# Row maxima of an attention block turned on VectorE and placed by GpSimd, four heads at a time

## The chip, the cores and the metric

The kernel runs on the 8 cores of one Trainium2 chip, one sequence of the batch to each core, with no traffic between the cores. The metric is the device time of the slowest core in microseconds (us). Before the change it is 644.92 us (median of 3 runs, 644.74 to 645.19).

A core has five engines that run in parallel and meet at semaphores: TensorE (PE, the matrix products; PEld is its loading of the stationary operand), VectorE (DVE), ScalarE (ACT), GpSimd (POOL) and SyncE (SP, which here issues the DMAs). Matrix products are written to PSUM, which has eight banks of 512 fp32 columns per partition. POOL cannot be used on PSUM in this program; it works between tiles of SBUF.

## The reference, cut to what matters

```python
x = x + 0.5 * ffn(layernorm(x), ...)       # first cell network
x = x + attention(layernorm(x), ...)       # 16 heads of 64, causal
x = x + 0.5 * ffn(layernorm(x), ...)       # second, the same weights

def ffn(inputs, ...):                      # inputs: 512 tokens x 128 a core
    nodes = {-1: inputs}
    for c in range(6):                     # six cells, each takes earlier nodes
        q, k, v = (ew[c, n] * (node @ We[e] + be[e]) for n, (node, e) in ...)
        nodes[c] = act_w[c] * mha(q, k, v, Wq[c], Wk[c], Wv[c], Wo[c]) + q
    return layernorm(nodes[5]) * ln_g + ln_b

def mha(q, k, v, ...):                     # 8 heads of 16
    scores = einsum('bqhd,bkhd->bhqk', qh, kh) / sqrt(16)
    attn = softmax(scores)                 # exp(scores - row maximum) / row sum
    return einsum('bhqk,bkhd->bqhd', attn, vh) ... @ wo
```

Wq and Wk are drawn 64 times larger than usual, so that the scores are large and the row maximum has to be subtracted accurately. Each of the two cell networks has 6 cells x 8 heads x 512 x 512 scores.

## The kernel before, in words

The program is `ffn1`, `attention`, `ffn2`, one after the other. The change touches only the function `ffn`, which is used twice.

**Stages, slots, positions.** A stage `t` is one block of 128 query tokens (RB) of one cell, with all 8 heads; a cell has R = 4 stages and a network STAGES = 24. A slot `n` is two heads of a stage (HU = 2), so a stage has SLOTS = 4 slots and a network N = 96. An item is one head of a slot: item 2n + k. A group is four heads (GROUP = 4), that is two slots. Each engine has its own list of work, written out by a loop over positions `p`; at position p, TensorE computes the scores of slot p, and the slots that entered earlier are carried further by fixed lags (TURN_LAG, EXP_LAG). The table of `schedule` hangs the jobs of a stage (`tokens`, `heads`, `node`, `q`, `k`, `v`) on thirds of positions that are counted from the last `mix` of the stage. Each engine runs its list in order, so a waiting instruction holds all behind it.

**The way of one slot before the change.**
1. `scores` (L378): one matmul per head gives scores [128 tokens x 512 keys] in one of SCORE_BANKS = 2 banks; it waits until the item two before has been reduced.
2. `maxima` on VectorE (L598): the negated row maximum of each item, read from PSUM, to `neg_max`.
3. `split` on POOL (L716, L720): the maximum as two bf16 parts, `neg_parts`.
4. `turn` on TensorE (L386), TURN_LAG = 2 positions later: a matmul against the identity turns the parts into rows, `neg_rows`, in the bank `neg`.
5. `place_neg` on ScalarE (L523): the rows are copied to partitions 96 and up of `queries`, repeated over the two heads.
6. `shifted` (L398), EXP_LAG = 3 positions later: the scores once more, now transposed (keys on partitions), with the maxima subtracted by the rows that were placed (`keys` has ones there for the right head). Four matmuls per head into one of two `shifted` banks.
7. `exp` on ScalarE (L515), then after each group `mix` (L411): 16 products of 32 columns with fp32 values, four heads side by side in the partitions of one bank. ScalarE copies it (`mixed_out`, L530), TensorE turns it (`tokens`, L421), VectorE divides by the row sums (L607, L610).
8. Once for a stage: `heads` (L428), `node` (L435, L437) and then `q` (L441) for the stage four later, which needs this node. The new queries are taken by ScalarE (L545), split in three bf16 parts by VectorE (L616) and POOL (L730, L733), and brought to their six places in `queries` by six DMAs of SyncE (L802). `scores` of the first slot of that later stage waits until all six have landed (`q_placed`). Once for a cell the same is done with `k` (L446, six DMAs), and `v` (L452).

## Time and profile before

| | before |
|---|---|
| median of 3 runs | 644.92 us |
| profiled execution, span of the slowest core | 642.0 us (core 4; the others 638.9 to 641.8) |
| PE busy | 556.3 us, 87% of the span |
| ACT busy | 453.8 us, 71% |
| DVE busy | 416.3 us, 65% |
| POOL busy | 195.5 us, 30% |
| granted TensorE clock, mean over the span | 0.951 to 0.964 of full speed |

The times of the trace come from one profiled execution, the slowest core of it. Its own time is given as the span, 642.0 us from the first instruction to the last; the median of the timed runs is 2.9 us longer, since a timed run also takes in what lies around the instructions. A row of a timeline gives start, duration, engine, line of the kernel, operation, output<-input, shapes and count. Consecutive matmuls overlap in the pipeline, so the distance from start to start says what one costs, not its duration. The two cell networks take about 26 to 262 us and 389 us to the end; the attention lies between.

### The profile page before, as it was taken

The numbers are of one execution on the slowest core, as the hardware profiler recorded it, in microseconds if no ns is written. First come the engines' busy times: TensorE is split into PE (matmuls) and PEld (weight loads), VectorE is DVE, ScalarE is ACT, GpSimd is POOL, SyncE is SP. The second block draws the span as 40 slices with busy tenths as digits, with TensorE's granted clock in tenths as the row PEclk, the third lists the DMA queues.
The fourth block names the chain that finished last, engine by engine and source line by source line (L and its number), as shares of the span: only waits on it lengthen the run. The fifth ranks groups of instructions, "written<-read, shape, count | busy, mean of one in ns | idle before, by whom it ended". The sixth has DMA issues, their size and how long they took to land. (4 is left out here: it accounts for less than half of the span.)

```text
span 642.0 us, 22067 instructions; the slowest of 8 cores (638.9 to 642.0 us)
## 1 busy us (share of the span) xinstructions
PE 556.3 (87%) x6496; PEld 362.7 (57%) x6496; DVE 416.3 (65%) x894; ACT 453.8 (71%) x1047; POOL 195.5 (30%) x557
## 2 busy tenths in 40 slices
PE   4399989999999998388999883499989999999994
PEld 2347656666666666124556551256666666666663
DVE  4257657777767774539878752267667777777763
ACT  3067768888888888345577552178878888888884
POOL 6222232332423221056445100332322324242210
PEclk9999999999999999687999997579999999999997
DMA  2533460221413110011111000430221513131100
GB/s 60 101 87 74 136 182 19 50 54 28 73 24 72 25 28 2 1 47 49 38 45 47 10 2 12 64 73 20 60 38 24 73 23 78 27 73 28 23 11 18
DMA packets 57039, 30.42 MB, mean 47 GB/s; under 512 B 43744, under 2 KB 54112, under 8 KB 56800
## 3 DMA queue, kind: packets, MB, share of 16 engines
q1 hardware_dynamic: 56928, 29.02, 21.5%
q8 instruction: 60, 0.98, 0.7%
q14 instruction: 51, 0.42, 0.3%
HBM read 6.18 MB, written 0.26 MB: 10 GB/s over the span
## 5 line engine op out<-in xcount | busy, mean ns | idle before, releaser
L598 DVE TENSOR_REDUCE ffn_neg_max<-ffn_score 128x1 f32<-128x512 f32 x384 | 256.4, 687 | 110.7 <-PE ffn_score L378 109.9
L515 ACT ACTIVATE ffn_probs<-ffn_shifted 128x512 f32<-128x512 f32 x384 | 228.8, 596 | 19.2 <-PE ffn_shifted L398 12.6
L378 PE MATMUL ffn_score<-keys,queries 96*128 96x512 bf16 x384 | 152.2, 397 | 20.3 <-DMA keys<-ffn_k_parts 20.0
L398 PE MATMUL ffn_shifted<-queries,keys 128*128 128x128 bf16 x1536 | 152.3, 222 | 8.0 <-ACT queries L523 4.4
L398 PEld LDWEIGHTS ffn_shifted<-queries,keys 128*128 128x128 bf16 x1536 | 98.6, 98 | 50.5 <-issue 26.7
L716 POOL TENSOR_TENSOR ffn_neg_parts<-ffn_neg_max,zero 128x2 bf16<-128x2 f32 x192 | 37.5, 196 | 277.4 <-DVE ffn_neg_max L598 277.4
L411 PE MATMUL ffn_mix<-ffn_probs,values 128*32 128x128 f32 x3072 | 104.1, 276 | 2.5 <-ACT ffn_mixed L530 1.2
L411 PEld LDWEIGHTS ffn_mix<-ffn_probs,values 128*32 128x32 f32 x3072 | 79.3, 110 | 14.6 <-issue 8.2
L523 ACT ACTIVATE queries<-ffn_neg 4x256 bf16<-4x256 f32 x192 | 72.4, 377 | 7.1 <-PE ffn_neg L386 2.1
L378 PEld LDWEIGHTS ffn_score<-keys,queries 96*128 96x128 bf16 x384 | 38.2, 100 | 44.8 <-issue 42.1
L720 POOL TENSOR_TENSOR ffn_neg_parts<-ffn_neg_max,ffn_neg_parts 128x2 bf16<-128x2 f32 x192 | 37.4, 195 | 27.9 <-POOL ffn_neg_parts L716 0.6
L386 PEld LDWEIGHTS ffn_neg<-ident_h,ffn_neg_parts 128*4 128x4 bf16 x192 | 15.4, 80 | 51.8 <-issue 51.4
L386 PE MATMUL ffn_neg<-ident_h,ffn_neg_parts 128*4 128x128 bf16 x192 | 42.1, 219 | 0.0
L1245 DVE TENSOR_REDUCE a_neg_max<-a_score 128x2 f32<-128x256 f32 (+3 forms) x32 | 25.6, 822 | 20.0 <-PE a_score L1024 19.7
L530 ACT ACTIVATE ffn_mixed<-ffn_mix 128x128 f32<-128x128 f32 x96 | 26.4, 275 | 15.8 <-PE ffn_mix L411 14.3
L1165 ACT ACTIVATE a_probs<-a_score,a_neg_max 128x128 f32<-128x128 f32 (+3 forms) x64 | 33.1, 533 | 5.1 <-DVE a_neg_max L1245 4.3
L545 ACT ACTIVATE ffn_q_parts<-ffn_project,folded 128x128 bf16<-128x128 f32 x48 | 17.4, 363 | 25.7 <-PE ffn_project L441 25.7
L730 POOL TENSOR_TENSOR ffn_q_parts<-ffn_q_left,zero 128x128 bf16<-128x128 f32 x48 | 20.4, 426 | 44.6 <-DVE ffn_q_left L616 44.1
L610 DVE TENSOR_TENSOR ffn_tok_heads<-ffn_work,ffn_inv_sums 128x64 f32<-128x64 f32 x96 | 21.6, 225 | 17.2 <-DVE ffn_inv_sums L607 16.5
L421 PE MATMUL ffn_work<-ident,ffn_mixed 128*128 128x128 f32 x96 | 27.0, 281 | 4.4 <-DVE ffn_tok_heads L610 2.2
L1020 PE MATMUL a_score<-a_k_rot,a_q_rot 64*128 64x128 f32 (+3 forms) x128 | 24.7, 484 | 6.8 <-ACT a_probs L1165 4.8
L539 ACT ACTIVATE ffn_nodes<-ffn_work,folded 128x128 f32<-128x128 f32 x48 | 17.6, 368 | 16.4 <-PE ffn_work L437 16.4
(135 smaller groups left out, 722.0 us busy)
## 6 DMA issues: line engine op xcount, KB each, us to landing
queries<-ffn_q_parts SPq DMA_DIRECT2D x288, 32.0 KB, 2.1
keys<-ffn_k_parts SPq DMA_DIRECT2D x72, 128.0 KB, 3.9
fold_given<-in_cells SPq DMA_DIRECT2D x6, 513.5 KB, 5.7
aw_weights<-in_attention_weights SPq DMA_DIRECT2D x1, 2048.0 KB, 11.7
a_q_swap<-a_q_raw SPq DMA_DIRECT2D x28, 64.0 KB, 2.0
a_k_swap<-a_k_raw SPq DMA_DIRECT2D x28, 64.0 KB, 2.0
aw_tables<-in_rope SPq DMA_DIRECT2D x1, 512.0 KB, 13.5
x<-in_x SPq DMA_DIRECT2D x1, 256.0 KB, 3.8
```

Of the source, the lines that this page charges most:

```text
L378: pe.matmul(score_bank[:, item % SCORE_BANKS, :], queries[t % R][0:TERM_ROWS, h, q * P:(q + 1) * P], keys[c % 2][0:TERM_ROWS, h, :], start ...
L386: mm = pe.matmul(neg_rows[:, q * P:(q + 1) * P], neg_parts[n % 4][:, q, :, :].rearrange("p a h -> p (a h)"), sh.ident_h[:, :], start=True, ...
L398: mm = pe.matmul(shifted_bank[:, k, at * RB:(at + 1) * RB], keys[t // R % 2][:, h, j * P:(j + 1) * P], queries[t % R][:, h, :], start=True ...
L411: mm = pe.matmul(mix_out[32 * h:32 * h + 32, :], values[c % 2][:, j, GROUP * (g % GROUPS) + h, :], probs[g % CHAIN][:, h, j, :], start=(j ...
L421: mm = pe.transpose(work_bank[:, 0, q * P:(q + 1) * P], mixed[i % 2][:, q * P:(q + 1) * P], sh.ident[:, :])
L515: act.activation(probs[g % CHAIN][:, h, j:j + count, :].rearrange("p j q -> p (j q)"), shifted_bank[:, k, :], ACT.Exp).then_inc(exp_done, 1)
L523: act.activation(queries[t % R][SHIFT_AT:SHIFT_AT + SHIFT_ROWS, s * HU:(s + 1) * HU, :], neg_rows.unsqueeze(1).broadcast_to([SHIFT_ROWS, H ...
L530: act.activation(mixed[g % 2][:, :], mix_out, ACT.Copy).then_inc(mixed_ready, 1)
L598: dve.tensor_reduce(neg_max[n % 4][:, k:k + 1], score_bank[:, item % SCORE_BANKS, :], AX.X, ALU.max, negate=True).then_inc(max_done, 1)
L716: pool.tensor_tensor(out=parts[:, :, 0, :], in0=m[:, :].rearrange("p (q h) -> p q h", q=CS), in1=sh.zero[:, 0:2].rearrange("p (q h) -> p q ...
L720: pool.tensor_tensor(out=parts[:, :, 1, :], in0=m[:, :].rearrange("p (q h) -> p q h", q=CS), in1=parts[:, :, 0, :], op=ALU.subtract).then_ ...
L1165: last = act.activation(probs[par][:, a, P_AT[i]:P_AT[i] + (i + 1) * P], score_pair[(n + g) % 2][:, a, col:col + (i + 1) * P], ACT.Exp, bi ...
```

## The change

Per group of four heads and not per slot, the maxima are split, turned and placed:

- `split` works on [128 x 4] and runs every second position (48 times a network instead of 96).
- `turn` leaves TensorE. VectorE transposes `neg_parts` in four blocks of 32x32 (L584 of the changed kernel), one position after the group's last slot (TURN_LAG = 1).
- `place_neg` leaves ScalarE. POOL copies the 8 rows, repeated over four heads, to `queries` (L721 of the changed kernel).
- EXP_LAG is 4 instead of 3: `shifted`, `exp`, `mix`, and all jobs that are counted from them come one position later.
- The bank `neg` becomes a third score bank: `scores` waits for the item three before.
- Both groups of a stage are mixed into one bank, copied by ScalarE at once ([128 x 256]), turned by two transposes one after the other, and divided by VectorE as eight heads ([128 x 8] and [128 x 128]).

```diff
-SHIFT_ROWS = 2 * HU
+SHIFT_ROWS = 2 * GROUP
-TURN_LAG = 2
-EXP_LAG = 3
+BLOCK = 32
+TURN_LAG = 1
+EXP_LAG = 4
@@ schedule
-            at(3 * position + (TOKENS0_AT if g < GROUPS - 1 else TOKENS_AT), "tokens", GROUPS * t + g)
+        at(3 * position + TOKENS_AT, "tokens", t)
@@ banks
-        SCORE_BANKS = 2
-        score_bank, shifted_bank, mix_bank, neg_bank, project_bank, work_bank = (...)
+        SCORE_BANKS = 3
+        score_bank, shifted_bank, mix_bank, project_bank, work_bank = (...)
+        mix_out = mix_bank[:, 0, 0:GROUPS * RB]
@@ TensorE
-            def turn(n):
-                pe.wait_ge(neg_split, n + 1)
-                wait(pe, neg_placed, n)
-                for q in range(CS):
-                    mm = pe.matmul(neg_rows[:, q * P:(q + 1) * P],
-                                   neg_parts[n % 4][:, q, :, :].rearrange("p a h -> p (a h)"), sh.ident_h[:, :],
-                                   start=True, stop=True)
-                mm.then_inc(neg_turned, 1)
@@ shifted
-                if k == 0:
-                    pe.wait_ge(neg_placed, n + 1)
+                if n % GROUP_SLOTS == 0 and k == 0:
+                    pe.wait_ge(neg_placed, n // GROUP_SLOTS + 1)
@@ ScalarE
-            def place_neg(n):
-                t, s = divmod(n, SLOTS)
-                act.wait_ge(neg_turned, n + 1)
-                wait(act, shifted_ready, 2 * SLOTS * (t - R + 1))
-                act.activation(queries[t % R][SHIFT_AT:SHIFT_AT + SHIFT_ROWS, s * HU:(s + 1) * HU, :],
-                               neg_rows.unsqueeze(1).broadcast_to([SHIFT_ROWS, HU, RB]), ACT.Copy)\
-                    .then_inc(neg_placed, 1)
@@ VectorE
+            def turn(g):
+                dve.wait_ge(neg_split, g + 1)
+                wait(dve, neg_placed, g - 1)
+                for b in range(0, RB, BLOCK):
+                    last = dve.transpose(neg_rows[g % 2][SHIFT_AT:SHIFT_AT + BLOCK, b:b + BLOCK],
+                                         neg_parts[g % 2][b:b + BLOCK, :])
+                last.then_inc(neg_turned, 1)
@@ VectorE, the loop over positions
                 if p < N:
                     maxima(p, 0)
+                if turn_group(p) is not None:
+                    turn(turn_group(p))
@@ POOL
+            def place_neg(g):
+                t, half = divmod(g, GROUPS)
+                pool.wait_ge(neg_turned, g + 1)
+                wait(pool, shifted_ready, 2 * SLOTS * (t - R + 1))
+                pool.wait_ge(res_offset, 1)
+                pool.wait_ge(q_third, issued["q"])
+                pool.wait_ge(k_third, issued["k"])
+                wait(pool, neg_split, g + 1)
+                pool.tensor_copy(queries[t % R][SHIFT_AT:SHIFT_AT + SHIFT_ROWS, half * GROUP:(half + 1) * GROUP, :],
+                                 neg_rows[g % 2][SHIFT_AT:SHIFT_AT + SHIFT_ROWS, :].unsqueeze(1)
+                                 .broadcast_to([SHIFT_ROWS, GROUP, RB])).then_inc(neg_placed, 1)
+                pool.wait_ge(neg_placed, g + 1)
@@ POOL, the loop over positions
-                if p < N:
-                    split(p)
+                if p < N and p % GROUP_SLOTS == GROUP_SLOTS - 1:
+                    split(p // GROUP_SLOTS)
+                if turn_group(p) is not None:
+                    place_neg(turn_group(p))
```

**TensorE, before**, from the position in which a stage issues its `q` product (L441) to the first scores of the next stage (L378 that waits for `ffn1_q_placed2`). The name in brackets is the semaphore waited for.

```order
L441 MATMUL ffn1_project<-ffn1_nodes,folded 128x128 [waits ffn1_k_rest,ffn1_node_ready]
L398 MATMUL ffn1_shifted<-queries1,keys0 128x128 [waits ffn1_exp_done,ffn1_neg_placed]
L398 MATMUL ffn1_shifted<-queries1,keys0 128x128 x3
L378 MATMUL ffn1_score<-keys0,queries1 128x512 [waits ffn1_max_done]
L386 MATMUL ffn1_neg<-ident_h,ffn1_neg_parts1 4x128 [waits ffn1_neg_split,ffn1_neg_placed]
L398 MATMUL ffn1_shifted<-queries1,keys0 128x128 [waits ffn1_exp_done]
L398 MATMUL ffn1_shifted<-queries1,keys0 128x128 x3
L411 MATMUL ffn1_mix<-ffn1_probs5,values0 32x128 [waits ffn1_exp_done,ffn1_v_ready,ffn1_mixed_ready]
L411 MATMUL ffn1_mix<-ffn1_probs5,values0 32x128 x15
L378 MATMUL ffn1_score<-keys0,queries2 128x512 [waits ffn1_q_placed2,ffn1_max_done]
```

The same place in the changed kernel: the `q` product is now L432, `shifted` L392, `mix` L407 and `scores` L382.

```order
L382 MATMUL ffn1_score<-keys0,queries1 128x512 [waits ffn1_q_placed1,ffn1_max_done]
L432 MATMUL ffn1_project<-ffn1_nodes,folded 128x128 [waits ffn1_v_ready,ffn1_node_ready]
L392 MATMUL ffn1_shifted<-queries0,keys0 128x128 [waits ffn1_exp_done,ffn1_neg_placed]
L392 MATMUL ffn1_shifted<-queries0,keys0 128x128 x3
L382 MATMUL ffn1_score<-keys0,queries1 128x512 [waits ffn1_max_done]
L392 MATMUL ffn1_shifted<-queries0,keys0 128x128 [waits ffn1_exp_done]
L392 MATMUL ffn1_shifted<-queries0,keys0 128x128 x3
L407 MATMUL ffn1_mix<-ffn1_probs3,values1 32x128 [waits ffn1_exp_done,ffn1_v_ready]
```

The matmul of the maxima between `scores` and `shifted` is gone, and the `q` product has moved from the last position of a stage's scores to the first position of the next, right behind the scores that wait for the queries of another stage (`q_placed1`).

**VectorE, before**, one stage or so: row maxima (L598), the division of one group (L607, L610), the rest of the queries (L616).

```order
L607 RECIPROCAL ffn1_inv_sums0<-ffn1_work 128x4 [waits ffn1_mix_turned,ffn1_divided]
L610 TENSOR_TENSOR ffn1_tok_heads1<-ffn1_work,ffn1_inv_sums0 128x64 [waits ffn1_sums_inverted,ffn1_heads_turned]
L598 TENSOR_REDUCE ffn1_neg_max3<-ffn1_score 128x1 [waits ffn1_neg_split,ffn1_scores_ready]
L616 SCALAR_TENSOR_TENSOR ffn1_q_left2<-ffn1_project,folded,ffn1_q_parts2 128x128 [waits ffn1_q_first,ffn1_q_third]
L598 TENSOR_REDUCE ffn1_neg_max3<-ffn1_score 128x1 [waits ffn1_scores_ready]
```

The same in the changed kernel, where the maxima are L577, the transposes L584, the division L593 and L596, and the rest of the queries L602.

```order
L584 STREAM_TRANSPOSE ffn1_neg_rows1<-ffn1_neg_parts1 32x32 x3
L602 SCALAR_TENSOR_TENSOR ffn1_q_left3<-ffn1_project,folded,ffn1_q_parts3 128x128 [waits ffn1_q_first,ffn1_q_third]
L577 TENSOR_REDUCE ffn1_neg_max0<-ffn1_score 128x1 [waits ffn1_scores_ready] x3
L593 RECIPROCAL ffn1_inv_sums0<-ffn1_work 128x8 [waits ffn1_mix_turned,ffn1_divided]
L596 TENSOR_TENSOR ffn1_tok_heads0<-ffn1_work,ffn1_inv_sums0 128x128 [waits ffn1_sums_inverted,ffn1_heads_turned]
L577 TENSOR_REDUCE ffn1_neg_max1<-ffn1_score 128x1 [waits ffn1_neg_split,ffn1_scores_ready]
L584 STREAM_TRANSPOSE ffn1_neg_rows0<-ffn1_neg_parts0 32x32 [waits ffn1_neg_split,ffn1_neg_placed]
L584 STREAM_TRANSPOSE ffn1_neg_rows0<-ffn1_neg_parts0 32x32 x3
L577 TENSOR_REDUCE ffn1_neg_max1<-ffn1_score 128x1 [waits ffn1_scores_ready] x3
```

There is one division a stage instead of two, and eight transposes, which wait for POOL's `split` with the next maxima queued behind them.

## Rows read from the trace of the kernel before

**Rows 1.** The page's head and its section 1: busy time and share by engine.
```profile
span 642.0 us, 22067 instructions; the slowest of 8 cores (638.9 to 642.0 us)
PE 556.3 (87%) x6496; PEld 362.7 (57%) x6496; DVE 416.3 (65%) x894; ACT 453.8 (71%) x1047; POOL 195.5 (30%) x557
```

**Rows 2.** Busy time in 30 us of ffn1: all engines; then the row maxima alone.
```profile
120.00:150.00 30.00, 29.71 (x417) 20.00 (x416) 22.24 (x47) 26.54 (x61) 10.91 (x38) 1.00 0.28 54
...
120.00:150.00 30.00, 18.63 (x28) 1.00 0.28 54
```

**Rows 3.** Groups of instructions over the span: busy us, mean ns, idle before.
```profile
L598 DVE TENSOR_REDUCE ffn_neg_max<-ffn_score 128x1 f32<-128x512 f32 x384 | 256.4, 687 | 110.7 <-PE ffn_score L378 109.9
...
L386 PE MATMUL ffn_neg<-ident_h,ffn_neg_parts 128*4 128x128 bf16 x192 | 42.1, 219 | 0.0
...
L730 POOL TENSOR_TENSOR ffn_k_parts<-ffn_k_left,zero 128x512 bf16<-128x512 f32 x12 | 13.9, 1155 | 5.9 <-DVE ffn_k_left L622 5.7 <-issue 0.2
...
L764 POOL MEMSET queries<- 32x1024 bf16 x4 | 3.8, 946 | 0.5
```

**Rows 4.** Timeline of PE, 196 to 202 us: start us, duration us, instruction.
```profile
195.98 0.38 PE L378 MATMUL ffn_score<-keys,queries 96*128 96x512 bf16 x1
196.29 0.22 PE L386 MATMUL ffn_neg<-ident_h,ffn_neg_parts 128*4 128x128 bf16 x1
196.44 0.40 PE L398 MATMUL ffn_shifted<-queries,keys 128*128 128x128 bf16 x4
...
196.79 0.38 PE L378 MATMUL ffn_score<-keys,queries 96*128 96x512 bf16 x1
197.01 0.44 PE L441 MATMUL ffn_project<-ffn_nodes,folded 128*128 128x128 f32 x2
197.42 0.38 PE L398 MATMUL ffn_shifted<-queries,keys 128*128 128x128 bf16 x4
...
200.78 0.38 PE L378 MATMUL ffn_score<-keys,queries 96*128 96x512 bf16 x1
201.30 0.38 PE L398 MATMUL ffn_shifted<-queries,keys 128*128 128x128 bf16 x4
```

**Rows 5.** Timeline of ACT: the copies that place the maxima.
```profile
196.90 0.38 ACT L523 ACTIVATE queries<-ffn_neg 4x256 bf16<-4x256 f32 x1
...
200.78 0.38 ACT L523 ACTIVATE queries<-ffn_neg 4x256 bf16<-4x256 f32 x1
```

**Rows 6.** Timeline of DVE: a division and two maxima; then two small operations.
```profile
201.15 0.17 DVE L607 RECIPROCAL ffn_inv_sums<-ffn_work 128x4 f32<-128x4 f32 x1
...
201.66 1.29 DVE L598 TENSOR_REDUCE ffn_neg_max<-ffn_score 128x1 f32<-128x512 f32 x2
...
31.21 0.15 DVE L192 TENSOR_TENSOR folded<-ffn_work,fold_by_edge 128x3 f32<-128x3 f32 x1
31.28 0.41 DVE L194 TENSOR_TENSOR folded<-fold_given,fold_by_node 128x256 f32<-128x256 f32 x1
```

**Rows 7.** Timeline of POOL: the two instructions of one split.
```profile
201.44 0.20 POOL L716 TENSOR_TENSOR ffn_neg_parts<-ffn_neg_max,zero 128x2 bf16<-128x2 f32 x1 [0.47 <-DVE ffn_neg_max L598]
201.77 0.19 POOL L720 TENSOR_TENSOR ffn_neg_parts<-ffn_neg_max,ffn_neg_parts 128x2 bf16<-128x2 f32 x1
```

**Rows 8.** From scores to placed queries: timelines, then the page's DMA issues (us to landing).
```profile
187.76 0.38 PE L378 MATMUL ffn_score<-keys,queries 96*128 96x512 bf16 x1
...
188.76 0.36 ACT L545 ACTIVATE ffn_q_parts<-ffn_project,folded 128x128 bf16<-128x128 f32 x1
...
154.44 4.09 SPq L802 DMA_DIRECT2D queries<-ffn_q_parts  x6
...
194.03 5.20 SPq L802 DMA_DIRECT2D keys<-ffn_k_parts  x6
...
queries<-ffn_q_parts SPq DMA_DIRECT2D x288, 32.0 KB, 2.1
```

113 lines of the change are left out of this document (56 added, 57 removed).

## The prediction

> **What bounds the kernel now.** Read the page first: PE is busy 87% of the 642.0 us, ACT 71%, DVE 65%, POOL 30% [rows 1]. An average over unlike stages says little, so next comes a table of busy time by stretch. Inside ffn1 PE is busy 29.71 us of 30 at full clock, ACT 26.54, DVE 22.24, POOL 10.91 [rows 2]. The same 30 us hold 28 row maxima, and a stage has 8, so a stage takes 8 / 28 x 30 = 8.57 us; in the timeline of PE I count 8.50 from one stage's scores to the next. TensorE sets the pace of the two networks; ScalarE is close behind it. The groups of instructions show 192 turning matmuls, and 110 us in which VectorE waits for scores [rows 3]: VectorE has room, which the change spends.
>
> The last view is the timeline of PE, read by distances from start to start [rows 4]. Scores at 196.79 are followed by another matmul after 0.22 us. Where the turning matmul stands between, it starts 0.31 after the scores (195.98 to 196.29) and `shifted` 0.15 after that: 0.46 instead of 0.22. One turning matmul costs 0.24 us of PE, not its 219 ns of busy time. Two more gaps: `shifted` starts 0.41 after the q product and, at 201.30, 0.52 after the scores. Both starts are 0.14 us after the end of a copy by ScalarE that places maxima (196.90 + 0.38, 200.78 + 0.38) [rows 5], so they wait for `neg_placed`.
>
> **The change part by part.**
>
> *Removed from TensorE.* Four turning matmuls a stage, 4 x 0.24 = 0.96 us. The two waits on placing are worth 0.52 - 0.22 = 0.30 and 0.41 - 0.22 = 0.19 at most; together 0.48 [rows 4, 5]. With the maxima placed earlier than needed, a stage of TensorE would take 8.50 - 0.96 - 0.48 = 7.06 us.
>
> *Removed from ScalarE.* Four copies of 0.38 us a stage [rows 5] and one of two copies of the mixed heads. ScalarE falls from 26.54 / 30 x 8.5 = 7.5 us a stage to about 5.9 and bounds nothing.
>
> *Added to VectorE.* Today's floor for a stage: two queued maxima take 1.29 us with 0.69 for the second, so the first gives way after 0.60; a lone one takes 0.69 [rows 3, 6]. With a mixture, 8 x 0.63 = 5.0 us. The division takes 0.51 from the reciprocal to the next instruction (201.15 to 201.66) [rows 6]; there is one instead of two, with twice the columns, say 0.58. The rest of the queries is about 0.3. Sum 5.9. The eight transposes of 32x32 are in no row. From below: small operations follow each other after 0.07 us (31.21 to 31.28) [rows 6], so four are 0.3. From above: nothing overlaps, and each takes as long as a whole small operation with some columns, 0.15 to 0.18, say 0.2: four are 0.8. Each turn also waits for the split. A split takes 0.53 us from start to end [rows 7] plus two hand-overs of about 0.1, some 0.7; one maximum (0.69) lies over it, so the wait is 0 to 0.15. Two turns a stage: 0.6 to 1.9 us. VectorE then needs 6.5 to 7.8 us; I take the middle, 7.2. So VectorE meets TensorE's 7.06.
>
> Here a rule of the Trainium skill speaks against the change (VectorE: DVE Perf Modes, "Two Vector instructions with no wait between them"): an instruction whose input or output starts in another block of 32 partitions than the last one's is held until all earlier ones have finished. All four transposes read different blocks, so by that rule the upper end holds. No row here shows an instruction held so. It is the third rival below.
>
> *Added to POOL.* A placing copy of 8 partitions x 512 elements. Nearest rows: a fill of 1024 elements takes 946 ns, a two-input operation of 512 elements 1155 ns [rows 3]. Halving the fill gives about 0.5, so 0.5 to 1.2; I take 0.8, nearer the fill since it has one input. POOL's work for two positions is then split 0.5, copy 0.8, and once a stage the queries, under 1 us, against 3.6 us of time: hidden. What waits for it is `shifted`, two positions (over 3 us) after the turn begins; turn 0.6 + copy 0.8 + hand-overs 0.2 fit. If VectorE lags by its three banks, `shifted` may wait 0.3 us; that costs little, since VectorE goes on.
>
> *EXP_LAG 4.* The q product moves one position later, while the scores that need it stay. Between them lie four positions, one whole stage, instead of five. That makes a loop whose length is a floor for the stage. Scores at 187.76, ScalarE's copy of the queries ends at 189.12, 1.36 later; SyncE starts 0.1 after that; six issues take 4.09, so the last starts 3.50 after the first; it lands 2.1 after its issue [rows 8]. Sum 1.36 + 0.1 + 3.50 + 2.1 = 7.06 us, perhaps 0.1 less with an idle ScalarE. Today it has 5 / 4 x 8.5 = 10.6 us and nobody waits. After the change it is as long as the stage. It is also exposed to the keys: once a cell SyncE issues the six key DMAs for 5.20 us [rows 8], two positions ahead of a q product, and POOL spends 2 x 1.155 us on the key parts [rows 3] between one placing and the next split, for which VectorE's transposes wait with the maxima queued behind. I count 1.0 us lost for each of the 10 key jobs in mid-network (0 to 2).
>
> *Third score bank.* It lets VectorE work through `mix`, the 1 us in which TensorE produces no scores. It costs nothing; without it VectorE's idle times would stay and the 7.2 would not be reached.
>
> *Fill.* One more position at each end of each network with half the engines empty: about 1.5 us each, 3 us for both (0 to 5). In the slower clock at the start of ffn2 it could be a bit more.
>
> *Sum.* Three floors of 7.06, 7.2 and 7.06 us in one stage, on engines that wait for each other in order, don't add up to 7.2. I put 0.3 on top: 7.5. That is 1.0 less than 8.5. 48 stages x 1.0 = 48; less 10 x 1.0 for the keys and 3 for the fill: 35 us gained. The profiled execution would go from 642.0 to 607; the median is 2.9 above it, so 645 - 35 = **610 us**.
>
> **Rivals.**
>
> 1. *TensorE stays the bound.* Transposes at the low end, loop at 6.9, little coupling: a stage of 7.1. 48 x 1.4 = 67, less 5 for keys and fill: 583 to 595, middle 590. For it: VectorE's wait of 110 us. Against: the loop's own 7.06.
>
> 2. *The query loop is the bound* because landing or issue is slower than in the rows chosen: 0.5 us more is a stage of 7.6 to 7.9 and is seen as waits of scores on the DMA of queries. 48 x 0.75 - 13 = 23 gained: 622. For it: it has no slack. Against: six issues in 4.09 is no lucky case, other issues are similar when the parts are ready.
>
> 3. *VectorE is the bound*, transposes held and in full: 7.8 plus 0.1 for coupling, 7.9. 48 x 0.6 = 29, less 13: 16 gained, 629. For it: the rule cited, and in-order waits for the split. Against: only that short operations overlap now.
>
> 4. *The placing is too slow, and the kernel slower.* The loop shifted -> rest of that position and the next one -> maximum -> split -> maximum ahead of the turn -> turn -> copy -> shifted of the group two on spans four positions. Without the copy it is 3.0 + 0.7 + 0.7 + 0.6 + 0.2 = 5.2 us, so the stage passes 8.5 only if the copy on POOL takes over 3.3 us, against 0.5 to 1.2 bounded above. At 4.0 us a stage takes 9.2, 48 x 0.7 = 34 more: 680. For it: eight partitions at 96 and up, with a repeated source, is a form that no row shows. Against: the slowest POOL row of 512 elements is a third of that.
>
> **How the numbers follow.** The forecast (balanced floors, 602 to 618) 0.45; rival 1 0.20; rival 2 0.13; rival 3 0.17; rival 4 0.03; the remaining 0.02 is for gain and loss cancelling within 0.2% of 645, that is 643.6 to 646.2, about what a measurement of this kernel can tell from no change. The range is from 592, half way into rival 1, to 632, beyond rival 3. Faster by over 0.2%: 0.95, within 0.02, slower 0.03.
>
> **What would show each step.** Turning matmul: PE has no instruction of it, and scores are followed by `shifted` after 0.22. Waits on placing: no gap ending 0.14 after a placing copy. VectorE: busy share above 85% between 120 and 240 us, maxima that mostly start without idle time, transposes between 0.07 and 0.2 us apart. Loop: `scores` at the first slot of a stage waits for the DMA of queries, for a few tenths of a us; rival 2 if over half a us in nearly every stage. Keys: one longer stage in four. Placing: a copy of 0.5 to 1.2 us. Forecast wrong if the stage is below 7.2 or above 7.8 us.

## The result: slower by 2.7%, not faster by 5%

| | before | after |
|---|---|---|
| median of 4 runs each, us | 644.95 (644.74 to 645.19) | 662.45 (660.73 to 662.51) |
| span of the profiled execution, us | 642.0 | 661.0 |
| four stages of ffn2 in mid-network, us | 34.70 | 37.93 |

The ratio is 1.0266, with a 95% interval from 1.0244 to 1.0287. The prediction was 610 us, with 592 to 632 as its range: wrong in sign and by 52 us. Medians from here on leave out executions in which the cores of one die ran at a lower clock and longer, so some are 1 to 4 us below those that the expectations quote.

The page of the changed kernel, head and section 1; it answers to [rows 1]:

```profile
span 661.0 us, 20783 instructions; the slowest of 8 cores (652.3 to 661.0 us)
PE 526.7 (80%) x6304; PEld 366.2 (55%) x6304; DVE 479.0 (72%) x1182; ACT 361.6 (55%) x807; POOL 218.0 (33%) x463
```

The work moved as the change says: ScalarE lost 92 us of busy time, TensorE 30, VectorE gained 63. But no engine is busy for more than 80%, and TensorE, 87% before, is less busy in a longer span. It waits. Groups of instructions of the changed kernel (busy us, mean ns | idle time ahead, and what ended it), which answer to [rows 3]:

```profile
L584 DVE STREAM_TRANSPOSE ffn_neg_rows<-ffn_neg_parts 32x32 bf16<-32x32 bf16 x384 | 78.7, 205 | 23.7 <-POOL ffn_neg_parts L709 17.6
L721 POOL COPY queries<-ffn_neg_rows 8x512 bf16<-8x512 bf16 x96 | 58.5, 609 | 163.1 <-DVE ffn_neg_rows L584 146.9 <-PE ffn_shifted L392 16.0 <-POOL ffn_q_parts L737 0.3
...
L443 PE MATMUL ffn_project<-folded,ffn_nodes 128*128 128x128 f32 x96 | 17.0, 332 | 12.6 <-DVE ffn_q_left L602 12.6
```

The transposes take 205 ns each, a little above the 0.2 that was the upper end of the range given, and the copy 0.61 us, inside its own. The last row is one that the prediction never spoke of: the `v` product, which waits 12.6 us for VectorE's rest of the queries. The waits of TensorE put it beside the others (total us, times, longest us):

```profile
PE ffn_score L382 <- DMA queries<-ffn_q_parts: 13.2, 10, 5.3
PE ffn_work L421 <- DVE ffn_tok_heads L596: 12.7, 26, 1.0
PE ffn_project L443 <- DVE ffn_q_left L602: 12.6, 9, 1.6
PE ffn_score L382 <- DVE ffn_neg_max L577: 9.6, 13, 1.2
```

One stage, by the timelines of PE and then DVE of the changed kernel (start us, duration us; in brackets the idle time ahead and its releaser):

```profile
188.56 0.38 PE L382 MATMUL ffn_score<-keys,queries 96*128 96x512 bf16 x1 [1.05 <-DMA queries<-ffn_q_parts]
188.88 0.46 PE L432 MATMUL ffn_project<-ffn_nodes,folded 128*128 128x128 f32 x2
...
189.40 0.38 PE L382 MATMUL ffn_score<-keys,queries 96*128 96x512 bf16 x1
189.62 0.39 PE L392 MATMUL ffn_shifted<-queries,keys 128*128 128x128 bf16 x4
191.26 1.13 PE L443 MATMUL ffn_project<-folded,ffn_nodes 128*128 128x128 f32 x8 [1.25 <-DVE ffn_q_left L602]
192.32 1.08 PE L407 MATMUL ffn_mix<-ffn_probs,values 128*32 128x128 f32 x32
193.33 0.39 PE L382 MATMUL ffn_score<-keys,queries 96*128 96x512 bf16 x1
...
189.76 0.86 DVE L584 STREAM_TRANSPOSE ffn_neg_rows<-ffn_neg_parts 32x32 bf16<-32x32 bf16 x4
190.66 0.35 DVE L602 SCALAR_TENSOR_TENSOR ffn_q_left<-ffn_project,folded,ffn_q_parts 128x128 f32<-128x128 f32 x1
190.92 0.68 DVE L577 TENSOR_REDUCE ffn_neg_max<-ffn_score 128x1 f32<-128x512 f32 x1
193.83 1.29 DVE L577 TENSOR_REDUCE ffn_neg_max<-ffn_score 128x1 f32<-128x512 f32 x2 [2.22 <-PE ffn_score L382]
```

Read it from the top. Scores wait for the queries. Then the `q` product fills the project bank, and in the same position, once a cell, stands the `v` product, which needs that bank back. The bank is free when VectorE has made `q_left`; VectorE has it behind the four transposes. Meanwhile TensorE, in order, produces no scores from 189.40 to 193.33, so VectorE itself idles for 2.22 us. Each engine is held by the other. With EXP_LAG 3 the `q` product stood one position earlier, away from `v`.

The table of `schedule` says why they met, and it corrects what was said of it ahead of the prediction: not all jobs of a stage are counted from its last `mix`. In all cells but the second `v` is counted from the first slot of its cell, without the lag:

```python
        if c != 1:
            at(3 * c * cell_slots + V_AT, "v", c)
```

So the lag moves `q` and leaves `v` where it is. The `q` job that hangs on stage t stands in position 4t + 8 + EXP_LAG. With 3 no `q` job falls on 16c, where the `v` of cell c stands; with 4 one does, for t = 4c - 3. The old `v` place is right for the old lag only.

How long the stages are can be read from the starts of the last matmul of the node product. Changed kernel, ffn2, four stages of a cell:

```profile
491.80 0.39 PE L428 MATMUL ffn_work<-ffn_heads_out,folded 128*128 128x128 f32 x2
503.71 0.39 PE L428 MATMUL ffn_work<-ffn_heads_out,folded 128*128 128x128 f32 x2
511.82 0.39 PE L428 MATMUL ffn_work<-ffn_heads_out,folded 128*128 128x128 f32 x2
521.32 0.39 PE L428 MATMUL ffn_work<-ffn_heads_out,folded 128*128 128x128 f32 x2
529.73 0.39 PE L428 MATMUL ffn_work<-ffn_heads_out,folded 128*128 128x128 f32 x2
```

11.91, 8.11, 9.50 and 8.41 us. Before they were 8.87, 8.90, 8.48 and 8.45 (mean 8.68, where the prediction read 8.5 from one stage). Even the shortest, 8.11, is not the 7.5 that was predicted. The first of the four is the stage with `v`: 3.0 us more than before.

### The profile page after: what moved, and what is told of

It reads as the page before. It is cut to its first block and busy times, and to the rows that moved or that the text cites. A ratio compares the mean times of both kernels' runs of the same rounds, so it can differ in the third digit from the quotient of the medians.

```text
span 661.0 us, 20783 instructions; the slowest of 8 cores (652.3 to 661.0 us)
## 1 busy us (share of the span) xinstructions
PE 526.7 (80%) x6304; PEld 366.2 (55%) x6304; DVE 479.0 (72%) x1182; ACT 361.6 (55%) x807; POOL 218.0 (33%) x463
## 5 line engine op out<-in xcount | busy, mean ns | idle before, releaser
L577 DVE TENSOR_REDUCE ffn_neg_max<-ffn_score 128x1 f32<-128x512 f32 x384 | 249.4, 684 | 70.4 <-PE ffn_score L382 65.4
L503 ACT ACTIVATE ffn_probs<-ffn_shifted 128x512 f32<-128x512 f32 x384 | 213.6, 596 | 27.9 <-PE ffn_shifted L392 24.1
L382 PE MATMUL ffn_score<-keys,queries 96*128 96x512 bf16 x384 | 152.8, 400 | 42.6 <-DMA keys<-ffn_k_parts 19.8
L392 PE MATMUL ffn_shifted<-queries,keys 128*128 128x128 bf16 x1536 | 151.2, 222 | 9.2 <-ACT ffn_probs L503 6.3
L392 PEld LDWEIGHTS ffn_shifted<-queries,keys 128*128 128x128 bf16 x1536 | 115.2, 99 | 61.3 <-issue 35.5
L407 PE MATMUL ffn_mix<-ffn_probs,values 128*32 128x128 f32 x3072 | 109.1, 285 | 4.1 <-ACT ffn_probs L503 1.6
L721 POOL COPY queries<-ffn_neg_rows 8x512 bf16<-8x512 bf16 x96 | 58.5, 609 | 163.1 <-DVE ffn_neg_rows L584 146.9
L584 DVE STREAM_TRANSPOSE ffn_neg_rows<-ffn_neg_parts 32x32 bf16<-32x32 bf16 x384 | 78.7, 205 | 23.7 <-POOL ffn_neg_parts L709 17.6
L407 PEld LDWEIGHTS ffn_mix<-ffn_probs,values 128*32 128x32 f32 x3072 | 83.7, 114 | 17.3 <-issue 12.3
L382 PEld LDWEIGHTS ffn_score<-keys,queries 96*128 96x128 bf16 x384 | 38.5, 100 | 72.7 <-issue 70.3
L706 POOL TENSOR_TENSOR ffn_neg_parts<-ffn_neg_max,zero 128x4 bf16<-128x4 f32 x96 | 19.1, 199 | 101.2 <-DVE ffn_neg_max L577 98.1
L509 ACT ACTIVATE ffn_mixed<-ffn_mix 128x256 f32<-128x256 f32 x48 | 18.4, 384 | 54.6 <-PE ffn_mix L407 54.5
L1029 PE MATMUL a_score<-a_k_rot,a_q_rot 64*128 64x128 f32 (+3 forms) x128 | 24.3, 476 | 10.2 <-ACT a_probs L1174 9.2
L1266 DVE TENSOR_SCALAR a_probs<-a_probs,a_inv_sums 128x128 f32<-128x128 f32 (+1 forms) x64 | 31.1, 556 | 0.9
L443 PE MATMUL ffn_project<-folded,ffn_nodes 128*128 128x128 f32 x96 | 17.0, 332 | 12.6 <-DVE ffn_q_left L602 12.6
L421 PE MATMUL ffn_work<-ident,ffn_tok_heads 128*128 128x128 f32 x48 | 14.4, 300 | 12.9 <-DVE ffn_tok_heads L596 12.7
L432 PE MATMUL ffn_project<-ffn_nodes,folded 128*128 128x128 f32 x96 | 22.6, 320 | 2.5 <-DVE ffn_q_left L602 0.9
## 6 DMA issues: line engine op xcount, KB each, us to landing
aw_weights<-in_attention_weights SPq DMA_DIRECT2D x1, 2048.0 KB, 12.6
```

The costliest lines, as they stand in the source:

```text
L382: pe.matmul(score_bank[:, item % SCORE_BANKS, :], queries[t % R][0:TERM_ROWS, h, q * P:(q + 1) * P], keys[c % 2][0:TERM_ROWS, h, :], start ...
L392: mm = pe.matmul(shifted_bank[:, k, at * RB:(at + 1) * RB], keys[t // R % 2][:, h, j * P:(j + 1) * P], queries[t % R][:, h, :], start=True ...
L407: mm = pe.matmul(mix_out[32 * h:32 * h + 32, at:at + RB], values[c % 2][:, j, GROUP * (g % GROUPS) + h, :], probs[g % CHAIN][:, h, j, :], ...
L432: pe.matmul(project[:, 0:RB], weights(i // R, F_Q), nodes[:, i // R, cols(i)], start=True, stop=True)\
L503: act.activation(probs[g % CHAIN][:, h, j:j + count, :].rearrange("p j q -> p (j q)"), shifted_bank[:, k, :], ACT.Exp).then_inc(exp_done, 1)
L577: dve.tensor_reduce(neg_max[g % 4][:, item % GROUP:item % GROUP + 1], score_bank[:, item % SCORE_BANKS, :], AX.X, ALU.max, negate=True).th ...
```

## Experiments

Times are medians in us; ratios are to the kernel before on the same chip, with 95% intervals. At first two theories were set against each other: A, that the lag of four costs (`v` beside `q`, and the shorter loop of the queries); B, that VectorE's turns cost. Each later expectation says what its own A and B are.

**1. The `v` product moved.** In the changed kernel:

```diff
-V_AT = 2
+V_AT = 5
```

> The changed kernel with the v product one position later (V_AT 5 instead of 2), so that it no longer stands in the same position as the q product. Theory A (the later EXP_LAG brought q into v's position, and v waits on the project bank for VectorE's rest of the queries behind the transposes): the 12.6 us of waits of v's matmul on that rest and the 1 to 3 us in which VectorE has no scores once a cell go; the stage that takes 10.5 to 12 us each cell falls to about 9; 12 cells x 2 us: about 640 us. Theory B (the held transposes alone, 0.86 us a turn on VectorE): the time stays at 660 to 663 us.

Measured 640.4, ratio 0.9938 (0.9916 to 0.9960), as theory A had it: 22 less than the changed kernel. The waits of the `v` product fell:

```profile
L443 PE MATMUL ffn_project<-folded,ffn_nodes 128*128 128x128 f32 x96 | 14.8, 304 | 2.3 <-DVE ffn_q_left L602 2.3
```

10.3 us less waiting made some 20 us. Two stages with `v` of the changed kernel show where the rest comes from: rows of the timeline of PE, then busy time over the two stages (length, busy us of PE, PEld, DVE, ACT, POOL, then the granted clock):

```profile
495.84 1.43 PE L443 MATMUL ffn_project<-folded,ffn_nodes 128*128 128x128 f32 x8 [1.58 <-DVE ffn_q_left L602]
497.20 1.94 PE L407 MATMUL ffn_mix<-ffn_probs,values 128*32 128x128 f32 x32
...
573.06 1.13 PE L443 MATMUL ffn_project<-folded,ffn_nodes 128*128 128x128 f32 x8 [1.63 <-DVE ffn_q_left L602]
...
491.80:503.70 11.90, 10.00 (x123) 7.40 (x122) 7.56 (x20) 6.00 (x13) 2.94 (x9) 0.86 0.08 18
569.00:579.40 10.40, 8.28 (x123) 6.33 (x122) 7.35 (x20) 5.87 (x13) 2.87 (x8) 1.00 0.10 22
```

With `v` moved such a stage takes 8.1 us. With TensorE waiting 1.63 us it takes 10.4 at full clock, since VectorE, which sets the pace, idles 2.22 us. With about the same wait it takes 11.9 where the granted clock is 0.86 on average: the mixture behind the wait takes 1.94 us instead of 1.08, and VectorE idles 3.60. A collision thus costs 2.3 us, or 3.8 where the clock falls.

**2. The `q` product moved back by one third of a position** (Q_AT 12 to 11 in the changed kernel).

> The changed kernel with the q job one third of a position earlier (Q_AT 11 instead of 12), right behind the node it needs. It leaves v's position too, and gives the query loop about 1 us more. Theory A (collision and query loop): both the waits on v's bank and the 13 us of waits of scores on the DMA of queries go; the stages other than the floor of 8.1 us come close to it: 630 to 640 us. Theory B: 660 to 663 us.

Measured 650.2, 1.0088 (1.0060 to 1.0117), between the two ranges. It eases the `v` product (nine waits of 0.4 us, 3.8 in all, for 12.6) and the loop of the queries (3.3 us of waits for 13.2), but ordinary stages now take 8.54 and 9.25 in turn, and scores wait 15.4 us for maxima. Why that order is worse for VectorE was not settled.

**3. The lag alone, in the kernel before.**

```diff
-EXP_LAG = 3
+EXP_LAG = 4
```

> The kernel before with EXP_LAG 4 and nothing else: turning matmuls, ScalarE's placing and two banks stay. Theory A says that the lag is itself a cost, through q in v's position and the shorter query loop: v waits for the rest of the queries, which comes sooner than in the changed kernel, as no transposes are ahead of it; stages of 8.5 us hide most of the loop: 5 to 15 us slower than before, 650 to 660 us. Theory B says the lag costs nothing but the fill: 645 to 648 us.

Measured 669.54, 1.0375 (1.0321 to 1.0429): 24.6 us lost by one constant, more than either theory gave it. So with the lag at 4 all the rest of the change is worth a gain of about 7 us, and the lag more than eats it.

**4. One of four transposes, in the changed kernel.**

> The changed kernel with one of the four transposes of each turn, the exponential taken of its input times zero so that it stays finite; the rows of three blocks are left out. It takes 3 x 0.205 us x 2 = 1.2 us of VectorE from each stage. Theory B: 48 x 1.2 = 58 us less at most, about 610 us. Theory A: the floor stage falls from 8.1 to what TensorE and the query loop allow, 7.1 to 7.6, and the rest of the queries comes 0.6 us sooner once a stage, but the stages with k and v stay longer than 9: 625 to 640 us.

Measured 634.14, 0.9825 (0.9758 to 0.9893): 28 us less, inside theory A's range. The exps, whose input is now multiplied by zero, take 595 to 596 ns in both kernels, and the granted clock of this run's cores, 0.947 on average, is that of experiment 1, 0.946, so neither explains the gain. Taken alone this would say that VectorE is the larger piece. But the `v` product's waits fell here too, from 12.6 to 7.8 us, since a shorter turn frees the bank sooner. Experiment 9 parts them.

**5. The lag back at 3, in the changed kernel.**

> The changed kernel with EXP_LAG back at 3, all else kept. Theory A (the lag brings the q product into the position of the v product and shortens the query loop to four positions): both costs go, about 22 to 25 us as the lag alone cost in the kernel before; against it stands that shifted now follows the turn by one position, and turn 0.86 + copy 0.61 + hand-overs of 0.3 + a wait on the split of 0.3 is 2.1 us against a position of 2.0, so TensorE waits some tenths at each group. 640 us (632 to 650), and the v product no longer waits on VectorE. Theory B (the four transposes on VectorE are the whole loss, the lag costs nothing here): 655 to 670, with the waits on placing added.

Measured 744.1, 1.1522 (1.1489 to 1.1556). Both theories were far off: undoing the lag costs 82 us. TensorE's largest wait in this run:

```profile
PE ffn_shifted L392 <- POOL queries L721: 129.1, 90, 3.6
```

One place of it by the timelines of PE, then DVE and POOL:

```profile
211.37 0.38 PE L382 MATMUL ffn_score<-keys,queries 96*128 96x512 bf16 x1
...
213.31 0.38 PE L392 MATMUL ffn_shifted<-queries,keys 128*128 128x128 bf16 x4 [1.33 <-POOL queries L721]
...
211.25 0.86 DVE L584 STREAM_TRANSPOSE ffn_neg_rows<-ffn_neg_parts 32x32 bf16<-32x32 bf16 x4
...
212.55 0.61 POOL L721 COPY queries<-ffn_neg_rows 8x512 bf16<-8x512 bf16 x1 [2.25 <-DVE ffn_neg_rows L584]
```

From the turn's start at 211.25 to `shifted` at 213.31 are 2.06 us: 0.86 + 0.44 of hand-over + 0.61 + 0.15. My expectation had this 2.1 and compared it with a position of 2.0, as if `shifted` came a whole position after the turn. It comes after the scores of the next position only, which TensorE issues without waiting for the turn (211.37). So the wait is 1.4 us (129.1 / 90) at nearly every group, and the stage 10.2. The lag of four isn't a mistake: the new way of placing needs it.

**6. Moved `v`, and `q_left` ahead of the turn.**

```diff
+                for j in jobs[p][0]:
+                    job(*j)
                 if turn_group(p) is not None:
                     turn(turn_group(p))
-                for j in jobs[p][0]:
-                    job(*j)
```

> The changed kernel with V_AT 5 and with VectorE's q_left ahead of the turn instead of behind it. Theory A: V_AT alone gave 642; the query loop loses another 0.86 us, so the 1.0 to 1.4 us that the scores wait for the DMA of queries beside the key DMAs shrink to a few tenths, 10 times: 634 (628 to 640); in exchange shifted may wait a little for the placing. Theory B (VectorE's busy time alone sets the pace once v is moved): 640 to 643, since the order changes no busy time.

Measured 658.8, 1.0192 (1.0164 to 1.0220), some 18 worse than with V_AT alone, where I expected a gain; both ranges missed it. The DMA waits stayed (15.1 us). VectorE now waits for ScalarE's first part of the queries, with the turn queued behind (total us, times, longest us):

```profile
DVE ffn_q_left L602 <- ACT ffn_q_parts L525: 11.3, 28, 2.8
```

And scores wait 15.5 us for maxima instead of 7.7. An early place in an in-order queue isn't early when its input isn't there.

**7. The kernel before with lag 4: what of its 24.6 us is what.** First V_AT 5:

> The kernel before with EXP_LAG 4 and V_AT 5. EXP_LAG 4 alone took it from 645 to 669.5. Theory A1 (most of that is the v product that waits on the project bank for VectorE's q_left, and the clock that falls with it): 648 to 654. Theory A2 (most of it is the shorter query loop beside the key DMAs, which V_AT does not touch): 660 to 668.

Measured 663.8, 1.0285 (1.0247 to 1.0324), as theory A2 had it: `v` is worth 6 here (some 20 in the change, where the turn stands ahead of `q_left`; its waits in experiment 3 are 3.6 us). The rest is seen in places such as this one, timeline of PE of this run:

```profile
145.12 0.59 PE L378 MATMUL ffn_score<-keys,queries 96*128 96x512 bf16 x1 [2.34 <-DMA queries<-ffn_q_parts]
145.50 0.63 PE L441 MATMUL ffn_project<-ffn_nodes,folded 128*128 128x128 f32 x2
```

Scores wait 2.34 us for the queries, and what follows is slower, 0.59 for 0.38 and 0.63 for 0.39: that stage takes 12.1 us. Next, on top of it, the key jobs three positions later (K_AT 6 to 15):

> The kernel before with EXP_LAG 4, V_AT 5 and the key jobs three positions later (K_AT 15), one position behind a q job instead of two ahead of the next. EXP_LAG 4 with V_AT 5 gave 663.8 us, 18 more than before: 5 to 6 of them are the longer fill and drain of two networks, the rest stages of 9.6 to 12.1 in which scores wait up to 2.3 us for the DMA of queries. Theory A (the queries' DMAs stand behind the six of the keys on SyncE's queue, and the loop of four positions has no slack for it): the waits in mid-network go, 652 us (649 to 656). Theory B (four positions are too short for the queries with or without keys, or the waits come from the slower clock): 660 to 666.

Measured 664.8, 1.0314 (1.0288 to 1.0340), in theory B's range. The waits on the queries' DMA vanished from mid-network, but the key product now stands right behind `q`, and one stage of each cell takes 10.0 us. The edit moved the collision, so it does not part the theories. A cleaner one leaves the order alone and issues four of the six query DMAs (V_AT 5, K_AT 6):

> The kernel before with EXP_LAG 4 and V_AT 5 (663.8 us), where after the first four stages of each network only four of the six DMAs of the queries are issued (rows 16 to 47 of the queries keep old values). Theory A (the queries' loop is what costs the rest of the lag in mid-network): 1.2 us less in the loop takes the waits on the DMA of queries away where they are under 1.2 us, and halves the long ones: 654 (650 to 659), the longer fill stays. Theory B (these waits are only seen and cost nothing, the cost is elsewhere): 661 to 665.

Measured 653.05, 1.0128 (1.0096 to 1.0159), as theory A had it. Mid-network stages are nearly those of the kernel before again (8.4 to 9.0, one of 9.4). So the 24.6 us of the lag are 6 for `v`, 11 for the loop of the queries and 8 that stay. The last are put to the fill, by the starts of the node products: by the fifth of ffn1 this run is 4.6 us behind the kernel before, at the last of ffn1 5.1, and from there to the first of ffn2 it loses another 4.8.

**8. One wide transpose** (with V_AT 5). The four blocks lie in four groups of 32 partitions; one instruction of 128x32 turns each where it is, and POOL picks the rows from four places.

```diff
-                for b in range(0, RB, BLOCK):
-                    last = dve.transpose(neg_rows[g % 2][SHIFT_AT:SHIFT_AT + BLOCK, b:b + BLOCK],
-                                         neg_parts[g % 2][b:b + BLOCK, :])
-                last.then_inc(neg_turned, 1)
+                dve.transpose(neg_rows[g % 2][:, :], neg_parts[g % 2][:, :]).then_inc(neg_turned, 1)
...
+                for b in range(0, RB, BLOCK):
+                    last = pool.tensor_copy(
+                        queries[t % R][SHIFT_AT:SHIFT_AT + SHIFT_ROWS, half * GROUP:(half + 1) * GROUP, b:b + BLOCK],
+                        neg_rows[g % 2][b:b + SHIFT_ROWS, :].unsqueeze(1).broadcast_to([SHIFT_ROWS, GROUP, BLOCK]))
```

> The changed kernel with V_AT 5 and one transpose instruction of 128x32 (four blocks, each turned in its own 32 partitions) in place of four of 32x32; POOL then copies each block of rows by itself, four copies of 8 x (4 x 32) in place of one of 8 x 512. Theory A (VectorE's busy time sets the pace of a plain stage, 8.1 us, of which 1.7 are the turns): the turn falls from 0.86 to 0.2 to 0.3 us; leaving three transposes out gave 28 us on the changed kernel, so 642 - 25 = 617 (610 to 626). Rival (the loop from maxima over POOL to shifted sets the pace): POOL's four copies take 0.25 to 0.5 each, 1 to 2 us instead of 0.6, and eat the gain: 630 to 645, with shifted waiting for the placing. Rival B2 (TensorE and the query loop bound once v is moved): 636 to 642 whatever VectorE saves.

Measured 633.7, 0.9809 (0.9782 to 0.9835), as the rival had it. Groups of this run:

```profile
L719 POOL COPY queries<-ffn_neg_rows 8x128 bf16<-8x128 bf16 x384 | 111.6, 291 | 118.4 <-DVE ffn_neg_rows L583 78.6 <-PE ffn_shifted L392 27.9
...
L583 DVE STREAM_TRANSPOSE ffn_neg_rows<-ffn_neg_parts 128x32 bf16<-128x32 bf16 x96 | 19.8, 206 | 17.9 <-POOL ffn_neg_parts L706 17.4
```

Four times the partitions in the same 206 ns: VectorE's 78.7 us of turning became 19.8. Yet only some 7 us came of it. Scores now wait 25.4 us in 21 places for the queries' DMA. This is the fastest complete version, 1.9% under the kernel before.

**9. What VectorE's share is, once `v` is moved.** One transpose and one copy, V_AT 5:

> The changed kernel with V_AT 5 and one of the four transposes; the rows of the other three blocks are left out of the shift (zeros), and the exps have scale 0. Theory A (VectorE's stage of 8.1 us is a floor of its own, beside the v product): the two gains add, 662 - 20 - 28 = 614 (610 to 620). Theory B (most of the 28 us came from the v product, since a shorter turn frees the project bank sooner; with v moved the queries' loop bounds): 628 to 636, as the wide transpose gave.

Measured 620.7, 0.9633 (0.9600 to 0.9667): 20 us less than with V_AT alone, so of the 28 of experiment 4 some 8 belonged to `v`. It lies just above theory A's range. Part of it shows as a wait that the result listed and no theory named: TensorE's `heads` (L421) waits for the division, 12.7 us in the changed kernel, 12.3 with V_AT 5, 5.1 here. And the wide transpose with one block copied by POOL instead of four:

> The changed kernel with V_AT 5 and one wide transpose; after the first four stages of each network POOL copies one of the four blocks only (the rest of the shift rows keeps what was there; exps have scale 0), so placing takes 0.3 us instead of 1.28. All four blocks gave 634. Theory A (POOL's four copies ate the gain of the wide transpose, by holding up the queries' parts and the split): 612 to 622. Theory B (POOL had room for them): 630 to 636.

Measured 623.6, 0.9676 (0.9631 to 0.9720): 10 of the 13 us that lie between experiment 8 and x12_v_one were POOL's four copies; what is left is within the intervals of the two runs.

**10. The loop of the queries in the changed kernel.** Four of six query DMAs, on top of experiment 8:

> The changed kernel with V_AT 5 and the wide transpose (634.2 us), with four of the six DMAs of the queries after the first four stages of each network (rows 16 to 47 keep old values). Scores waited 25.4 us for these DMAs in 21 places, so 1.2 us each. Theory A (the loop of the queries now bounds): 616 (610 to 624), the waits under 8 us. Theory B (another loop of the same length stands right behind it): 628 to 634.

Measured 628.8, 0.9741 (0.9710 to 0.9771), 5 us less, in theory B's range. Theory A hoped for 18: the waits only halved, to 13.7 us. The same on top of x12_v_one, all three causes eased at once:

> The changed kernel with V_AT 5, one of four transposes (as in x12_v_one, exps with scale 0) and four of the six query DMAs after the first four stages of each network. Theory A (v product, VectorE's turns and the loop of the queries are the three pieces of the miss): the waits on the DMA of queries of 12.7 us halve and 6 to 8 us go: 614 (610 to 618), the predicted 610 within one per cent. Theory B (the lag and the turn cost more by another way, such as the fill): 619 to 622.

Measured 616.6, 0.9535 (0.9483 to 0.9588), in theory A's range: 4 us less than x12_v_one by the medians, 6 by the ratios.

**11. Three other ways at that loop, all on top of experiment 8.** Later key jobs:

> The changed kernel with V_AT 5, the one wide transpose of 128x32 (634.2 us with these two) and K_AT 15. There scores waited 25.4 us for the DMA of queries in 21 places. Theory A (keys ahead of queries on SyncE are most of that): 10 to 15 us go, 621 us (616 to 628). Theory B (the loop of queries is as long as a stage even without keys, since POOL's four placing copies take 1.28 us ahead of the queries' parts): the waits stay, 630 to 636.

Measured 641.6, 0.9940 (0.9915 to 0.9964), above both ranges: waits on the queries' DMA down to 10.4 us, but 7.6 us of waits on the placing and 10.0 on the exps in their stead. ScalarE issuing three of the DMAs:

> The changed kernel with V_AT 5, the one wide transpose, and the three DMAs of the queries' first part issued by ScalarE right behind the copy that makes it, instead of by SyncE; SyncE keeps the other three and the keys. Theory A (SyncE's serial issue, six in 4.1 us, is the largest piece of the query loop): the loop is shorter by up to 1.8 us, and the waits on the DMA of queries (25.4 us) fall under 8; ScalarE has 2 us a stage to spare for it: 620 us (614 to 628). Rival: an issue keeps ScalarE as long as SyncE, 0.6 us, so the exps behind it come 1.8 us late, TensorE waits for them in shifted, and the time is 632 to 645.

Measured 679.9, 1.0542 (1.0487 to 1.0597), the way of the rival and far beyond its 645. Timeline of ACT:

```profile
179.18 1.86 ACTq L530 DMA_DIRECT2D queries<-ffn_q_parts  x3
181.19 1.08 ACT L503 ACTIVATE ffn_probs<-ffn_shifted 128x512 f32<-128x512 f32 x2 [2.15 <-PE ffn_mix L407]
```

Three issues keep ScalarE for 1.86 us, and `shifted` waits 61.7 us in 46 places for the exps, TensorE's largest wait in this run. And half of the key DMAs issued behind the next queries:

> The changed kernel with V_AT 5, the wide transpose (634.2 us), and SyncE issuing the first three key DMAs at the key job and the other three behind the next six query DMAs; no product is moved and nothing is left out. Theory A (the keys' DMAs in SyncE's queue hold up the queries once a cell): the waits of scores on the DMA of queries fall from 25.4 to about 12 to 15 us, 625 us (620 to 630). Theory B (POOL, with its parts of the keys of 1.15 us each and four copies of 1.28 us, delays the queries, not SyncE): 632 to 636.

Measured 637.9, 0.9900 (0.9869 to 0.9932), above both ranges and 4 worse than without. The scores' waits for the queries fell, though less than theory A said, to 16.6 us from 25.4. But at the first boundary of a cell no query job stands close behind the key job, and the scores' waits for keys rose from 20.0 to 28.3 us.

**12. Two score banks instead of three,** in the changed kernel.

> The changed kernel, scores through two banks instead of three (the third is left idle). Theory A (VectorE is the floor of a stage at 8.1 us, so any time in which it waits for scores is lost): TensorE's mixture, 1.0 us without scores, costs VectorE 0.3 to 0.5 twice a stage, 48 x 0.6 to 0.8: 662 + 35 = 697 (685 to 705). Theory B (the lag, the v product and the queries bound the stage): VectorE's slack takes it, 662 to 672.

Measured 666.1, 1.0329 (1.0304 to 1.0354), theory B. The third bank is worth 4 us here, not 35.

## Why the prediction was wrong

The forecast was a sum: a stage of 7.5 us, 1.0 us for each key job, 3 for the fill. Taking the causes away one after the other:

| step | us | gives |
|---|---|---|
| changed kernel | 662.5 | |
| `v` product moved (x1) | 640.4 | 22 |
| three of four transposes out (x12) | 620.7 | 20 |
| two of six query DMAs out (x25) | 616.6 | 4 |
| predicted | 610 | 7 left |

The last two steps take away more than was mis-sized: the prediction had 1.3 us of turns in a stage and all six DMAs, x12 has 0.4 us of turns and x25 four DMAs. So some 7 us at least are not explained by these three causes (the interval of x25 is about 3 us to either side).

- **The step that failed first is EXP_LAG 4.** I followed the `q` product to its new position and asked only who needs its result. I did not ask what else stands there. The order of the changed kernel, quoted ahead of the prediction, has a hint: the `q` product L432 now waits for `v_ready`, where before it waited for `k_rest`, so the bank's user before it has become `v`. The schedule has the rest: `v` does not move with the lag, and once a cell both stand in one position. What the sum had no term for cost about 20 us, and with `v` moved the change gains 4 us where 35 were forecast.
- **The loop of the queries was seen, but not its length.** The prediction added up 7.06 us. In the changed kernel with V_AT 5, in ffn1, scores of three stages in a row wait for these DMAs (timeline of PE):

```profile
174.53 0.38 PE L382 MATMUL ffn_score<-keys,queries 96*128 96x512 bf16 x1 [1.10 <-DMA queries<-ffn_q_parts]
183.32 0.38 PE L382 MATMUL ffn_score<-keys,queries 96*128 96x512 bf16 x1 [0.97 <-DMA queries<-ffn_q_parts]
192.48 0.38 PE L382 MATMUL ffn_score<-keys,queries 96*128 96x512 bf16 x1 [1.14 <-DMA queries<-ffn_q_parts]
```

  From start to start these are 8.79 and 9.16 us. In the changed kernel the one from 179.68 to 188.56 can be taken apart: scores to the end of ScalarE's copy 1.30, then 0.1, first to last issue 3.7, landing 3.4 (the longest of the six), and 0.3 until the scores: 8.9. Two terms were too small. The last landing was taken as the median of 2.1; in this place the median is 2.0 and the longest 3.4. And the six issues in 4.09 us are at the short end: the six behind the copy at 188.76 of [rows 8] took 4.50, others of the kernel before up to 5.4. So rival 2's mechanism was there, beside others, and longer than its 7.6 to 7.9.
- **The key jobs** came as described and cost more. In ffn2 of the same run the stages with one take 10.7, 9.5 and 9.5 us instead of 8.1, so 1.4 to 2.6 each instead of 1.0. What holds them is not the DMAs but the other way that the prediction named: POOL's two key parts of 1.16 us stand between a placing and the next split, and the transposes wait, with the maxima queued behind (timeline of DVE); scores then wait 1.22 us for a maximum.

```profile
506.37 0.86 DVE L584 STREAM_TRANSPOSE ffn_neg_rows<-ffn_neg_parts 32x32 bf16<-32x32 bf16 x4 [1.21 <-POOL ffn_neg_parts L709]
```

- **VectorE was mis-sized: 7.2 us for a stage, measured 8.16.** Timeline of DVE, changed kernel with V_AT 5, a stage without a wait for scores:

```profile
488.72 0.86 DVE L584 STREAM_TRANSPOSE ffn_neg_rows<-ffn_neg_parts 32x32 bf16<-32x32 bf16 x4 [0.32 <-POOL ffn_neg_parts L709]
489.62 0.35 DVE L602 SCALAR_TENSOR_TENSOR ffn_q_left<-ffn_project,folded,ffn_q_parts 128x128 f32<-128x128 f32 x1
489.88 1.88 DVE L577 TENSOR_REDUCE ffn_neg_max<-ffn_score 128x1 f32<-128x512 f32 x3
491.67 0.20 DVE L593 RECIPROCAL ffn_inv_sums<-ffn_work 128x8 f32<-128x8 f32 x1
492.05 0.29 DVE L596 TENSOR_TENSOR ffn_tok_heads<-ffn_work,ffn_inv_sums 128x128 f32<-128x128 f32 x1 [0.17 <-DVE ffn_inv_sums L593]
492.26 0.68 DVE L577 TENSOR_REDUCE ffn_neg_max<-ffn_score 128x1 f32<-128x512 f32 x1
492.97 0.86 DVE L584 STREAM_TRANSPOSE ffn_neg_rows<-ffn_neg_parts 32x32 bf16<-32x32 bf16 x4
493.86 2.69 DVE L577 TENSOR_REDUCE ffn_neg_max<-ffn_score 128x1 f32<-128x512 f32 x4
496.88 0.20 DVE L584 STREAM_TRANSPOSE ffn_neg_rows<-ffn_neg_parts 32x32 bf16<-32x32 bf16 x1 [0.32 <-POOL ffn_neg_parts L709]
```

  By starts: the turns 0.90 and 0.89, `q_left` 0.26, eight maxima 1.79 + 0.71 + 2.70 = 5.20, the division 0.59, the wait on the split 0.32; together 8.16 (8.11 is the usual stage). Division and `q_left` were predicted to a few hundredths. The turns were not: I took about the middle of 0.6 and 1.9 a stage, and they are 1.79 plus 0.32. What that was worth: with three of four transposes out the kernel gains 20 us (x12), 0.4 a stage, since other limits stand close behind. Two bounds that differ by a factor of three on the engine that sets the pace are not a place for a middle. Rival 3 had this stage (7.9) and should have been the likeliest.
- **Where the 7 left sit.** Not at the head of ffn1: at its fifth node product x25 is at 99.5 us and the kernel before at 99.8. In the middle of ffn2 they show in the stages. Busy time of four stages of ffn2 in x25 (columns as above; the second number is PE's):

```profile
469.70:477.63 7.93, 7.83 (x123) 6.29 (x122) 6.42 (x13) 5.92 (x13) 2.87 (x8) 1.00 0.09 20
477.63:485.53 7.90, 7.81 (x118) 5.77 (x116) 6.80 (x14) 5.98 (x13) 2.96 (x9) 1.00 0.09 20
485.53:493.48 7.95, 7.52 (x116) 5.37 (x115) 6.32 (x14) 5.62 (x12) 5.05 (x10) 1.00 0.85 113
493.48:501.32 7.84, 7.53 (x116) 5.38 (x114) 6.41 (x13) 5.51 (x12) 2.87 (x8) 1.00 0.11 24
```

  The same stages took 8.87, 8.90, 8.48 and 8.45 before. In the first two, those with the `v` and the `k` product (0.89 and 0.86 us from start to start), TensorE has no wait: 7.9 is its own floor there, and the 7.06 of the prediction, taken from a stage without either, left these products out. They gain the 1.0 that was forecast. The other two gain 0.5 and 0.6; TensorE's gaps in them stand ahead of `shifted`, of scores and of `heads`, and which of them could go was not tried. How much the fill costs in the changed kernel stays open: the kernel before with lag 4, the other two causes eased, keeps 8 us of loss for which 3 were forecast.
- **The third bank** was said to be needed for the 7.2. It is worth 4 us in this kernel; what it would be worth in one without the other waits was not tried.
- **What came out as said:** no turning matmul and scores followed by `shifted` after 0.22 us (189.40 and 189.62 above); ScalarE relieved; the copy 0.61 us; no wait of weight on the placing while the lag is four (0.2 us in all).
- **Rival 4**, the slower side, had the placing as its mechanism, and that was not it. The kernel is slower by a route that none of the four named, with the loop of rival 2 and the turns of rival 3 on top of it at once. That is why 0.95 for faster was far too sure: the cases were made from engines' floors and taken one at a time, and none from positions that the lag moves.

## What to carry to other kernels

When a constant that sets a lag or a due time changes, list for every job that moves what stands in its new position on each engine and which bank it shares, before pricing anything; one neighbour here cost 20 us. Where two bounds lie far apart on the engine that sets the pace, forecast from the worse one. And an experiment that moves a job to take a wait away can put another in its place: to size a loop, shorten it where it stands.
